# A fused DiT block and expert on eight cores: reordered TensorE work around the cross attention, exponentials between bdV copies, and a square root behind its spread

**Profiler page.** The page is one execution under the profiler, slowest core; times in us unless marked ns, Lnnn a source line. Parts: engine busy times, 40 slices in busy tenths (PEclk is TensorE's granted clock), DMA queues, the critical chain, the costliest instruction groups (busy, mean ns, idle before and its releaser), DMA issues.

```text
span 71.0 us, 1416 instructions; the slowest of 8 cores (69.7 to 71.0 us)
## 1 busy us (share of the span) xinstructions
PE 63.7 (90%) x494; PEld 48.2 (68%) x494; DVE 45.6 (64%) x120; ACT 43.0 (60%) x96; POOL 16.4 (23%) x35
## 2 busy tenths in 40 slices
PE   5991999999799999999999999999989996899900
PEld 2321768677389876897876799996959495795900
DVE  0095295999947848497399355441868968359770
ACT  5200584639968995959554797910596597595010
POOL 4054049999990002000020002000000300003000
PEclk9999999999999999999999999999999999999996
DMA  0998999999999970000000000000000000000001
GB/s 1 206 75 197 289 364 285 295 319 206 183 276 327 366 306 21 0 0 14 5 0 0 0 0 0 9 0 0 0 0 0 0 9 0 0 0 0 0 0 37
DMA packets 2310, 6.73 MB, mean 95 GB/s; under 512 B 256, under 2 KB 768, under 8 KB 2048
## 3 DMA queue, kind: packets, MB, share of 16 engines
q1 hardware_dynamic: 2304, 6.65, 34.5%
HBM read 6.58 MB, written 0.07 MB: 94 GB/s over the span
## 4 chain that ended last, share of the span: by engine, by line
PE 69%; ACT 9%; DVE 8%; DMA 7%; issue 2%; SPq 1%; DVEq 0%; ACTq 0%
PE t_ps L850 9%; PE t_ps L873 8%; DMA nw<-in_all 7%; PE s_ps L826 6%; ACT prob L392 4%; PE u_ps L766 4%; DVE Klo L544 3%; PE s_ps L884 3%; PE s_ps L873 3%; PE s_ps L737 2%; PE t_ps L766 2%; ACT L454 2%; PE o_ps L742 2%; PE u_ps L773 2%; PE s_ps L981 1%
## 5 line engine op out<-in xcount | busy, mean ns | idle before, releaser
L392 ACT ACTIVATE prob<-s_ps,negmax 128x512 f32<-128x512 f32 x16 | 10.9, 700 | 4.1 <-DVE negmax L564 4.1
L564 DVE TENSOR_REDUCE negmax<-s_ps 128x1 f32<-128x512 f32 x16 | 10.4, 679 | 1.3 <-PE s_ps L826 1.2
L400 ACT COPY PT<-t_ps 128x512 f32<-128x512 f32 x13 | 7.7, 589 | 2.8 <-PE t_ps L850 2.7
L850 PE MATMUL t_ps<-ident,prob 128*128 128x128 f32 x56 | 8.4, 275 | 0.0
L850 PEld LDWEIGHTS t_ps<-ident,prob 128*128 128x128 f32 x56 | 6.6, 140 | 1.9 <-issue 1.1
L737 PE MATMUL s_ps<-const-bfloat16-1.0 128*128 128x512 bf16 x18 | 6.8, 522 | 0.8 <-PEq L1072 0.8
L349 POOL COPY rsum<-inverse 128x256 f32<-128x256 f32 x4 | 1.6, 398 | 21.2 <-DVE inverse L570 21.2
L873 PE MATMUL t_ps<-PT,V 128*64 128x128 f32 x96 | 5.9, 276 | 0.1
L406 ACT ACTIVATE mod<-o_ps,plus_one 128x1 f32<-128x1 f32 x2 | 0.5, 262 | 9.0 <-PE o_ps L742 9.0
L873 PEld LDWEIGHTS t_ps<-PT,V 128*64 128x64 f32 x96 | 5.2, 137 | 0.9 <-issue 0.9
L544 DVE TENSOR_TENSOR Klo<-u_ps,Khi 128x512 fp32r<-128x512 f32 x5 | 3.4, 689 | 2.8 <-ACT Khi L383 2.8
(11 more groups left out here) (225 smaller groups left out, 153.0 us busy)
## 6 DMA issues: line engine op xcount, KB each, us to landing
context<-in_all SPq DMA_DIRECT2D x1, 1040.0 KB, 10.5
outs<-in_all SPq DMA_DIRECT2D x1, 1024.0 KB, 17.4
cross<-in_all SPq DMA_DIRECT2D x1, 768.0 KB, 13.0
ffn<-in_all SPq DMA_DIRECT2D x1, 768.0 KB, 19.8
wq<-in_all SPq DMA_DIRECT2D x2, 256.0 KB, 6.5
wk<-in_all SPq DMA_DIRECT2D x2, 256.0 KB, 6.8
wv<-in_all SPq DMA_DIRECT2D x2, 256.0 KB, 7.1
fw<-in_all SPq DMA_DIRECT2D x1, 512.0 KB, 18.6
```

The source lines that it names most:

```text
L392: nc.scalar.activation(prob[:, head % 8, :], s_ps[bank], ACT.Exp, bias=negmax[:, head:head + 1], accum_out=psumr[:, head:head + 1]).then_i ...
L400: nc.scalar.copy(PT[:, slot, :, :], probs_bank(p, h)[:, :].rearrange("p (c q) -> p c q", c=QT)).then_inc(p_read, 1)
L564: nc.vector.tensor_reduce(negmax[:, head:head + 1], s_ps[2 * (p % 2) + h], AX_X, ALU.max, negate=True).then_inc(maxed, 1)
L850: last = nc.tensor.transpose(bank[:, c * P:(c + 1) * P], prob[:, head % 8, c * P:(c + 1) * P], ident[:, :])
```

**Timings so far.**

| what | before |
|---|---|
| time, median of 3 runs (lowest to highest) | 72.11 us (72.08 to 73.26) |
| span of the profiled execution, slowest core (core 7) | 71.0 us |
| spans of the eight cores | 69.7 to 71.0 us |
| TensorE matmul busy | 63.7 us (90%) |
| VectorE busy, ScalarE busy | 45.6 us (64%), 43.0 us (60%) |
| chain that ended last | TensorE 69%, ScalarE 9%, VectorE 8%, DMA 7% |
| granted TensorE clock, page's slices | 9 of 10 and over in all but the last |
| last y matmul starts | 49.30 us |
| score matmuls of the second eight heads (L966) | 53.34 us, 0.70 us |
| B2's 16 matmuls (L976) | 54.30 us, 1.09 us |

**Task.**

```python
B, S, CTX, D, H, DH = 2, 512, 32, 128, 16, 64      # INNER = 1024, DFF = 512
x = x + xcond(layernorm(x), cond, ctx)
x = x + expert(layernorm(x))
def xcond(x, t, context):
    h1 = adaln(x, t, norm1);  x = mha(h1, h1, wq, wk, wv, wo, bo) + x
    h2 = adaln(x, t, norm2);  x = mha(h2, context, wq2, wk2, wv2, wo2, bo2) + x
    h3 = adaln(x, t, norm3)
    a, gate = split(h3 @ w1 + b1)
    return a * gelu(gate) @ w2 + b2 + x
def expert(x):                                     # expert 0 alone
    z = x + relu(x @ w1 + b1) @ w2 + b2
    return layernorm(z) * gamma + beta
```

**Patch.** Four parts. On TensorE the product of context and wv2 leaves its place ahead of the last `add_y` and goes behind A2's first half; A2's first product takes its place, and the transpose of n2 moves from behind the sixth A2 product to behind the fifth. On ScalarE the two bdV copies and the two exponentials alternate. The centring matmul of 512 columns is two of 256, the first one ahead of the B2 matmuls. The spread matmul takes the variance instead of its root, and ScalarE's copy out of PSUM becomes a square root with the epsilon as bias.

```diff
--- before.py
+++ after.py
...
@@ -454,9 +454,8 @@
                     nc.scalar.activation(warm[:, 6:7], half[:, 0:1], ACT.Exp)
             act.wait_ge(zero_set, 2)
             act.wait_ge(cvT_done, 1)
-            for h in range(2):
-                nc.scalar.copy(own_half(bdV, h), by_pair(cvT_ps)[h * DH:(h + 1) * DH]).then_inc(cvT_read, 1)
             for j in range(2):
+                nc.scalar.copy(own_half(bdV, j), by_pair(cvT_ps)[j * DH:(j + 1) * DH]).then_inc(cvT_read, 1)
                 act.wait_ge(sub2_done, j + 1)
                 nc.scalar.activation(e2[:, heads(j), :], e2[:, heads(j), :], ACT.Exp).then_inc(exp2_done, 1)
             act.wait_ge(b2_done, 1)
@@ -478,8 +477,8 @@
 
             load_sqrt(4)
             root(4, N_X1)
-            act.wait_ge(std_spread, 1)
-            nc.scalar.copy(std[:, :], std_ps[:, 0:P]).then_inc(std_done, 1)
+            act.wait_ge(var_spread, 1)
+            nc.scalar.activation(std[:, :], std_ps[:, 0:P], ACT.Sqrt, bias=tiny[:, :]).then_inc(std_done, 1)
             act.wait_ge(eps4_done, 1)
             root(5, N_Z, eps4)
 
@@ -939,26 +938,29 @@
             spread_sums(3)
             for p in (PAIRS - 2, PAIRS - 1):
                 times_v(p)
+            def keys_times_wq2(p):
+                return mm(a2_ps[p // 4][:, (p % 4) * 2 * CTX:(p % 4 + 1) * 2 * CTX], wq2T[:, p, :], bdK[:, p, :, :], start=True, stop=True)
+
             add_y(PAIRS - 2)
             pe.wait_ge(cross_in, 16)
+            pe.wait_ge(spread_read, GROUPS)
             pe.wait_ge(*was_read(("CT", 0)))
-            context_times(wv2, cv_ps, 0, 2 * P).then_inc(cv_done, 1)
+            keys_times_wq2(0)
             add_y(PAIRS - 1).then_inc(y_done, 1)
             modulation(1).then_inc(mod_ps, 1)
-
-            pe.wait_ge(spread_read, GROUPS)
-            pe.wait_ge(*was_read(("CT", 0)))
-            def keys_times_wq2(p):
-                return mm(a2_ps[p // 4][:, (p % 4) * 2 * CTX:(p % 4 + 1) * 2 * CTX], wq2T[:, p, :], bdK[:, p, :, :], start=True, stop=True)
-
-            for p in range(6):
-                last = keys_times_wq2(p)
-                if p == 3:
-                    last.then_inc(a2_done, 1)
-            turn(n2[:, :], t_ps[0][:, 0:P], QT + 1).then_inc(turned, 1)
-            for p in (6, 7):
+            for p in (1, 2, 3):
                 last = keys_times_wq2(p)
             last.then_inc(a2_done, 1)
+            context_times(wv2, cv_ps, 0, 2 * P).then_inc(cv_done, 1)
+            keys_times_wq2(4)
+            turn(n2[:, :], t_ps[0][:, 0:P], QT + 1).then_inc(turned, 1)
+            for p in (5, 6, 7):
+                last = keys_times_wq2(p)
+            last.then_inc(a2_done, 1)
+            def centre_weights(j):
+                half = slice(j * 2 * P, (j + 1) * 2 * P)
+                return mm(ew1c_ps[:, half], centring[:, :], ew1[:, half], start=True, stop=True)
+
             pe.wait_ge(h2_done, 1)
             for j in range(2):
                 w = slice(j * 8 * CTX, (j + 1) * 8 * CTX)
@@ -971,14 +973,15 @@
                     last.then_inc(cvT_done, 1)
 
             modulation(2).then_inc(mod_ps, 1)
+            pe.wait_ge(ffn_in, 16)
+            pe.wait_ge(centring_done, 1)
+            centre_weights(0)
             pe.wait_ge(cvT_read, 2)
             for p in range(PAIRS):
                 last = mm(b2_ps[(p % 2) * DH:(p % 2 + 1) * DH, (p // 2) * D:(p // 2 + 1) * D],
                           bdV[:, p, :, :], outs[:, 1, p, :], start=True, stop=True)
             last.then_inc(b2_done, 1)
-            pe.wait_ge(ffn_in, 16)
-            pe.wait_ge(centring_done, 1)
-            mm(ew1c_ps, centring[:, :], ew1, start=True, stop=True).then_inc(ew1c_done, 1)
+            centre_weights(1).then_inc(ew1c_done, 1)
             for j in range(2):
                 pe.wait_ge(nrm2_done[j], 1)
                 for c in range(2 * j, 2 * j + 2):
@@ -1017,8 +1020,8 @@
             keep_clock(s_ps[2], WARM["expert's norm"])
             turn(x1s[:, :], t_ps[0][:, 2 * P:3 * P], QT + 3).then_inc(turned, 1)
             keep_clock(s_ps[2], WARM["expert's row"])
-            pe.wait_ge(root_done, 3)
-            mm(std_ps[:, 0:P], veps[:, N_X1:N_X1 + 1].to_broadcast([P, P]), ident[:, :], start=True, stop=True).then_inc(std_spread, 1)
+            pe.wait_ge(aggr_done, N_X1 + 1)
+            mm(std_ps[:, 0:P], meanvar[:, N_X1, 1:2].to_broadcast([P, P]), ident[:, :], start=True, stop=True).then_inc(var_spread, 1)
             pe.wait_ge(ew1c_read, 1)
             pe.wait_ge(x1T_done, 1)
             for c in range(FFC):
```

More of the change, by code:

```diff
@@ L212, in block_program @@
         centring_done, minus_done, eps4_done = sem("centring_done"), sem("minus_done"), sem("eps4_done")
-        ew1c_done, ew1c_read, b2w_done, b2w_read, std_spread, std_done = (
-            sem(v) for v in ("ew1c_done", "ew1c_read", "b2w_done", "b2w_read", "std_spread", "std_done"))
+        ew1c_done, ew1c_read, b2w_done, b2w_read, var_spread, std_done = (
+            sem(v) for v in ("ew1c_done", "ew1c_read", "b2w_done", "b2w_read", "var_spread", "std_done"))
         eup_done, relu_done, e_done = sem("eup_done"), sem("relu_done"), sem("e_done")
```

**Forecast.** Short steps passed between TensorE, VectorE and ScalarE were taken to set the end, each term worth what the next join lets through; 0.25 + 0.1 = 0.35 us off 72.11 us gave 71.75 us, range 71.35 to 72.15 us.

**After the run.** Run time went down by 0.63%.

| | before | after |
|---|---|---|
| time, median of 11 runs | 72.08 us | 71.74 us |
| ratio to before, 95% interval | | 0.9937 (0.9915 to 0.9959) |
| spans of the eight cores in the profiled execution | 69.7 to 71.0 us | 69.0 to 69.8 us |

The ratio puts the gain at 0.45 us of 72.08 us, between 0.30 and 0.61 us, and it is clear of the noise.

The account below looks back on a forecast made before the run.

Parts of the forecast that it names:

- The last y product 0.35 us earlier: TensorE, cross attention: cross values (0.64 us) leave the path, one A2 product (0.2 us) enters; y, statistics and n2 0.35 us earlier.
- The transpose of n2 leaves 0.2 us of it: TensorE: the moved values stand ahead of the transpose of n2, so about 0.2 us of y's gain remains.
- A2's first half, the table load and the second scores: A2's first half, its copy and the exponential's table load 0.6 us earlier; second scores 0.45 us earlier, held by TensorE's order.
- The second bdV copy, B2 and the filled wait: Second bdV copy ends near 54.5, not 54.0 us; B2 starts 0.25 us late; half the centring matmul fills TensorE's wait.
- The exponentials and their sums 0.3 us earlier: Cross attention: exponentials and their sums come 0.3 us earlier, so 0.2 to 0.3 us survive into the cross output.
- GpSimd releases the transposes of e2: Before, GpSimd releases the transposes of e2 at 56.27 us; after the change TensorE reaches them near 56.1 us.
- The way to the other side, 72.4 us: First exponential waits for VectorE as before, second bdV copy ends near 54.85 us, everything behind 0.3 us late: 72.4 us.
- a forecast 0.25 us: The cross attention's share of the forecast sum, 0.25 us, from 0.2 to 0.3 us surviving into the cross output.
- The expert 0.1 us: Expert: the spread no longer waits for the root, starts 0.15 us earlier; VectorE's zb limits the gain to 0.1 us.

**Why the prediction was right, and where it was off.**

**The outcome.** The forecast was 0.35 us off, 71.75 us; the measured ratio of 0.9937 is 0.45 us off. Main cause: the eight matmuls of the cross values left the way to the last y product and to the first half of A2. With TensorE's new order alone the store of the result came 0.63 us earlier (20.15 us against 20.78 us; such times count from the start of the weight load of the y product ahead of the last one). The other parts, in starts from the same mark: the centring product in halves gave 0.04 us (the transposes of e2 at 7.34 us with it and 7.38 us without, both with the new order and no alternation), the root behind its spread, alone, 0.08 us, and the alternation of copies and exponentials took 0.30 us back (store at 20.33 us with it, 20.03 us without). 0.63 + 0.04 + 0.08 - 0.30 = 0.45 us. The three moves of TensorE's new order were not run apart, so that the values are the one that counts is read from the chain and not shown by a run.

**The last y product 0.35 us earlier.** Right way, term too small: the statistics of y came 0.52 us earlier. The A2 product that took the values' place cost 0.17 us in the chain where 0.2 us was forecast; and the y product itself took 0.29 us of the chain instead of 0.42 us, as its weights (from 47.94 us) were loaded while the product ahead of it (from 47.80 us) ran, which the prediction did not count. 0.57 - 0.17 + 0.13 = 0.53 us.

**The transpose of n2 leaves 0.2 us of it.** The step was right in size, 0.35 to 0.2 us forecast: the values ahead of it took 0.16 us. As it started from 0.52 us, h2T came 0.36 us earlier.

**A2's first half, the table load and the second scores.** Forecast 0.6 and 0.45 us earlier, measured 0.75 and 0.71 us. The order of the waits was right. Before, the second scores waited for ScalarE's second A2 copy, behind a table load of 1.28 us; after, that copy was done at 51.70 us, and TensorE came to the second scores from the two transposes of the values at 51.75 us. Here a ScalarE wait of before became a TensorE one, as forecast, by 0.05 us.

**The second bdV copy, B2 and the filled wait.** This is the step that failed in its judgement. B2 was to start 0.25 us late and came 0.09 us late; the copy ended 0.33 us later than before, and not 0.5 us. But the prediction compared B2 with the kernel before and took the half centring product as filling the wait. The right comparison was with the same kernel without the alternation: B2 then starts 0.30 us earlier (5.78 against 6.08 us) with the same half product ahead of it, and the transposes of e2 do too (7.34 against 7.64 us). The half product can stand ahead of B2 with or without the alternation; the alternation adds a wait behind it, 0.23 us of idle matmul array ahead of B2.

**The exponentials and their sums 0.3 us earlier.** The first exponential came 0.50 us earlier, of which the alternation gave 0.14 us (5.22 against 5.36 us), and GpSimd's product 0.67 us earlier, of which it gave none (6.62 us either way): VectorE has the second half's maximum and subtraction between the first exponential and its sum, and those did not move. The second exponential came 0.04 us later for the alternation (6.05 against 6.01 us).

**GpSimd releases the transposes of e2.** The prediction read that from their weight load, which waited for GpSimd until 56.27 us. The load did, but the matmuls started 0.96 us behind the start of the whole centring product (55.33 and 56.29 us), and they do so in the kernel with TensorE's new order alone too; with the product in halves they start 0.53 to 0.54 us behind the second half, in three kernels in which GpSimd's result had been ready 0.11, 0.19 and 0.40 us. So these distances say that TensorE's own order, from B2 on, set the transposes in all of them. In the kernel before GpSimd was all but level (load 56.27 us, matmul 56.29 us); in the changed kernel an earlier exponential had nothing to gain there.

**The way to the other side, 72.4 us.** It needed the first exponential to wait for VectorE as late as before. It did not: VectorE's subtraction followed the first scores, which came 0.37 us earlier with h2T. With alternation and halves alone, and the values in their old place, that condition held. There B2 started 0.54 us late, but the half product that had gone ahead of it was worth 0.43 us, and the store was 0.08 us later than before, not 0.3 us.

**Why the cross attention kept 0.37 us of a forecast 0.25 us.** The y term was too small, and nothing behind it took the surplus. From h2T on, the path goes without a rest over the first scores, VectorE's maximum and subtraction, the first exponential and the second bdV copy to B2. h2T gained 0.16 us more than forecast, and B2 came 0.16 us earlier than forecast. Behind it the half product saved 0.43 us, so the transposes came 0.43 - 0.09 = 0.34 us earlier. The prediction's own figures, from 56.27 to 56.1 us, give 0.17 us there, and not the 0.2 to 0.3 us that it went on with; that the sum came as near as 0.1 us is in part luck.

**The expert 0.1 us.** The spread was to start 0.15 us earlier and did; 0.08 to 0.09 us reached the store. The step that VectorE's zb limits the gain was right: with this part alone the spread's early start reached the relu as 0.07 us, since VectorE comes to the relu from zb, and the last product goes at the relu's pace.

**What to carry to other kernels.**

Ask of each small product ahead of a join whether its result is wanted there, and put in its place one that someone behind the join waits for; here that was worth 0.63 us, the moves that went with it included. Where two queues of one engine's work alternate, price the alternation against the same kernel without it, not against the kernel before: both ways need their next reader traced, and if neither reader is waiting for the earlier one (the sums of the exponentials here, which VectorE came to no earlier), the later one (the bdV copies) simply comes late. Where a weight load waits for one engine and its matmuls stand behind a product of TensorE's own, look which of the two ends last. A net gain can hold a part that loses, so a change of four parts wants its parts run alone.

**What the runs showed of the hardware.**

**No weights were loaded ahead behind the narrow matmuls.** Behind the eight matmuls of 128x32 weights, the weight loader sat idle for 0.41 us ("[0.41 <-issue]" in the kernel before), and the y product's load started at the same time as its first matmul (49.30 us); behind the A2 product of full width the load started at 47.94 us, while that product was still in its 0.33 us from 47.80 us, and the y product took 0.29 us of the chain, not 0.42 us. The gap moved with the values: A2's fifth product, behind them now, shows the same 0.41 us of idle time. The Trainium skill, "TensorE: Matmul & The Clock Gate", section "Step-by-step: what each phase is for", says that TensorE may pull a weight load ahead of matmuls in flight where row groups do not conflict or the background buffer takes it; the overlap behind full products agrees with it. Why none came behind the narrow ones was not tested.

**A table load cost its own time.** In the kernel after, between ScalarE's copy of A2 (done at 49.92 us) and the exponential behind the load there is 1.28 us of load, with 0.01 to 0.02 us on either side. The Trainium skill, "ScalarE: Activation LUTs", section "What ACT_TABLE_LOAD costs", gives 1283 ns for the load, which this agrees with, and some 1380 ns of drain besides, of which this trace has none.
